# Two-expert slot blocks: 36 blocks of 128 tokens instead of 39 in a mixture-of-experts layer

**Trace summary.** One profiled execution on the slowest core, in us unless ns is written; L12 is line 12 of the kernel. 1 busy time (PEld: TensorE's weight loads), 2 busy tenths in 40 slices (PEclk: granted clock), 3 DMA queues, 4 the chain that ended last, 5 costly groups with the idle time before them and its releaser, 6 DMA issues.

```text
span 2185.7 us, 43684 instructions; the slowest of 8 cores (2173.0 to 2185.7 us)
## 1 busy us (share of the span) xinstructions
PE 1917.6 (88%) x17111; PEld 1355.8 (62%) x17111; DVE 1040.2 (48%) x2000; ACT 737.0 (34%) x1449; POOL 239.4 (11%) x353
## 2 busy tenths in 40 slices
PE   3898889997799989996999999999998999589960
PEld 2554347752368756995999989999996444234320
DVE  4877898467999522221222222222222555355644
ACT  1452149953279864332333323333332000000000
POOL 3002210000000000100111101010100000011105
PEclk8999999997999999998999999999999999899985
DMA  8873556688155597788787877887875578999998
GB/s 192 185 166 76 128 122 109 109 99 135 22 111 104 122 314 186 144 172 193 147 161 145 162 152 148 158 150 156 151 154 193 171 263 267 327 326 313 317 325 271
DMA packets 131160, 390.38 MB, mean 179 GB/s; under 512 B 13828, under 2 KB 48388, under 8 KB 123924
## 3 DMA queue, kind: packets, MB, share of 16 engines
q0 software_dynamic: 39024, 172.15, 44.9%
q1 hardware_dynamic: 67524, 142.56, 20.6%
q10 hardware_dynamic: 24416, 72.88, 9.9%
HBM read 449.63 MB, written 130.94 MB: 266 GB/s over the span
## 4 chain that ended last, share of the span: by engine, by line
PE 70%; DMA 14%; DVE 10%; issue 2%; ACT 2%; POOL 1%; SPq 0%; POOLq 0%; DVEq 0%; ACTq 0%
PE pp L767 32%; PE pp L797 12%; DVE cmx L1115 7%; DMA hq<-hid_d 5%; PE pp L628 4%; PE pp L541 4%; PE pp L615 3%; PE pp L589 3%; DMA hid_d<-hst 3%; PE pp L707 3%; PE pp L575 2%; DMA xt<-x 2%; PE pp L749 2%; DMA w<-w_b 1%; DMA out<-ya 1%
## 5 line engine op out<-in xcount | busy, mean ns | idle before, releaser
L767 PE MATMUL pp<-w,xgT 128*128 x6864 | 801.8, 273 | 1.0 <-DVE rs L1179 1.0
L767 PEld LDWEIGHTS pp<-w,xgT 128*128 128x128 bf16 x6864 | 655.3, 98 | 71.7 <-issue 1.5
L1189 DVE TENSOR_TENSOR hid<-sil,pp 128x256 bf16<-128x256 f32 (+1 forms) x440 | 182.1, 414 | 645.0 <-ACT sil L906 645.0
L797 PE MATMUL pp<-w,hq 128*128 x1716 | 386.9, 388 | 56.8 <-DMA hq<-hid_d 31.3
L1115 DVE TENSOR_REDUCE cmx<-pp 128x1 f32<-128x512 f32 (+3 forms) x640 | 350.2, 602 | 71.7 <-PE pp L589 38.8
L872 ACT ACTIVATE pt<-pp 128x512 bf16<-128x512 f32 (+3 forms) x640 | 300.2, 539 | 134.5 <-PE pp L631 83.7
L906 ACT ACTIVATE sil<-pp 128x256 f32<-128x256 f32 (+1 forms) x440 | 166.0, 378 | 530.2 <-PE pp L767 529.6
L797 PEld LDWEIGHTS pp<-w,hq 128*128 128x128 bf16 x1716 | 169.7, 100 | 273.7 <-issue 83.7
L589 PE MATMUL pp<-ka,qa 128*128 128x512 bf16 (+3 forms) x640 | 222.6, 364 | 46.1 <-DVE cmx L1115 29.5
L628 PE MATMUL pp<-qa,ka 128*128 128x128 bf16 x2176 | 217.2, 220 | 0.0
L1215 DVE TENSOR_TENSOR yac<-yac,pp 128x512 f32<-128x512 f32 x234 | 158.1, 686 | 112.8 <-PE pp L797 111.1
(11 more groups left out here) (117 smaller groups left out, 1192.8 us busy)
## 6 DMA issues: line engine op xcount, KB each, us to landing
w<-w_l POOLq DMA_DIRECT2D x176, 512.0 KB, 16.8
w_b<-w_l POOLq DMA_DIRECT2D x44, 1024.0 KB, 11.2
w<-w_b ACTq DMA_DIRECT2D x34, 1024.0 KB
hid_d<-hst SPq DMA_DIRECT2D x110, 256.0 KB, 10.6
hq<-hid_d SPq DMA_DIRECT2D x36, 768.0 KB
hq<-hid_d SPq DMA_DIRECT2D x36, 640.0 KB
y_d<-yac ACTq DMA_DIRECT2D x18, 1024.0 KB, 21.9
w<-w_b SPq DMA_DIRECT2D x10, 1024.0 KB
```

The source lines that it names most:

```text
L767: r = e.matmul(pp[:, po:po + 256], xgT[:, k * SLOTS + i * 128:k * SLOTS + (i + 1) * 128], w12[c % 2][k][:, bass.ds(v, 256)], start=k == 0, ...
L797: r = e.matmul(pp[:, bank * 512:(bank + 1) * 512], hq[n_quad % 3][:, ho:ho + 128], w3[s % 2][c][:, bass.ds(v, 512)], start=c == 0, stop=c ...
L1189: e.tensor_tensor(hid[n % 4][:].rearrange("p (j s) -> p j s", j=2)[:, 0:w, :], sil[n % 2][:].rearrange("p (j s) -> p j s", j=2)[:, 0:w, :] ...
```

**Timings so far.**

| what | value |
|---|---|
| profiled execution, time | 2187.62 us |
| its span, slowest core (fastest 2173.0) | 2185.7 us |
| PE busy | 1917.6 us, 88% |
| PE weight loads (PEld) busy | 1355.8 us, 62% |
| DVE busy | 1040.2 us, 48% |
| ACT busy | 737.0 us, 34% |
| chain that ended last: PE / DMA / DVE | 70% / 14% / 10% |
| first-stage matmuls (L767), share of that chain | 32% |
| second-stage matmuls (L797), share of that chain | 12% |
| bytes moved by DMA | 390.38 MB, mean 179 GB/s |
| granted TensorE clock, mean over the cores | 0.953 to 0.960 |

**Computes.**

```python
gate_logits = jnp.einsum('bsd,ed->bse', x, Wg)
top_v, top_i = jax.lax.top_k(gate_logits, 2)
mask = jnp.any(top_i[..., :, None] == jnp.arange(8), axis=-2)
gating = jax.nn.softmax(jnp.where(mask, gate_logits, -jnp.inf), axis=-1)
h1 = jnp.einsum('bsd,ehd->bseh', x, W1)      # hidden size 2730
h2 = jnp.einsum('bsd,ehd->bseh', x, W2)
hidden = jax.nn.silu(h1) * h2
expert_out = jnp.einsum('bseh,edh->bsed', hidden, W3)
return jnp.einsum('bsed,bse->bsd', expert_out, gating)
```

**Change tried.** There are 36 blocks: 28 full ones of one expert, and 8 whose two halves of 64 slots belong to two experts. Block 28+ex has in its upper half tokens of expert ex; its lower half is the table's. An expert's tokens are cut into units of 64: its first 64 go to the upper half of block 28+ex, pairs of the further units fill full blocks, and a unit left over goes to a lower half, as do full blocks over 28. The routing computes this with more DVE operations, and the constants change with it. In the expert stages a block of halves takes, for each full matmul, two matmuls of 64 stationary columns each, which write PSUM partitions 0 to 63 and 64 to 127. The number of pairs of blocks in a chunk falls from 20 (the last with one block) to 18, the number of groups of 4 blocks from 10 to 9.

```diff
-NBLK = 39
+NFULL = 28
+NBLK = NFULL + 8
 SLOTS = NBLK * 128
-NPAIR = 20
+NPAIR = NBLK // 2
 NGRP = 5
...
-NQUAD = 10
+NQUAD = 9
...
 def combine_at(tb):
-    return 12 + tb * 9
+    return 12 + tb * 8
+
+
+def group_end(g):
+    return (g // NGRP) * NPAIR + min((g % NGRP + 1) * 4, NPAIR)
 
 
...
                     for k in range(KC):
-                        r = e.matmul(pp[:, po:po + 256],
-                                     xgT[:, k * SLOTS + i * 128:k * SLOTS + (i + 1) * 128],
+                        xo = k * SLOTS + i * 128
+                        if i < NFULL:
+                            r = e.matmul(pp[:, po:po + 256], xgT[:, xo:xo + 128],
+                                         w12[c % 2][k][:, bass.ds(v, 256)],
+                                         start=k == 0, stop=k == KC - 1)
+                        else:
+                            e.matmul(pp[0:64, po:po + 256], xgT[:, xo:xo + 64],
                                      w12[c % 2][k][:, bass.ds(v, 256)],
                                      start=k == 0, stop=k == KC - 1)
+                            ex = i - NFULL
+                            r = e.matmul(pp[64:128, po:po + 256], xgT[:, xo + 64:xo + 128],
+                                         w12[c % 2][k][:, ex * 256:(ex + 1) * 256],
+                                         start=k == 0, stop=k == KC - 1)
...
                             for c in range(c1 - c0):
                                 ho = c * 512 + (i % 4) * 128
-                                r = e.matmul(pp[:, bank * 512:(bank + 1) * 512],
-                                             hq[n_quad % 3][:, ho:ho + 128],
+                                ps = pp[:, bank * 512:(bank + 1) * 512]
+                                if i < NFULL:
+                                    r = e.matmul(ps, hq[n_quad % 3][:, ho:ho + 128],
+                                                 w3[s % 2][c][:, bass.ds(v, 512)],
+                                                 start=c == 0, stop=c == c1 - c0 - 1)
+                                else:
+                                    e.matmul(ps[0:64, :], hq[n_quad % 3][:, ho:ho + 64],
                                              w3[s % 2][c][:, bass.ds(v, 512)],
                                              start=c == 0, stop=c == c1 - c0 - 1)
+                                    ex = i - NFULL
+                                    r = e.matmul(ps[64:128, :], hq[n_quad % 3][:, ho + 64:ho + 128],
+                                                 w3[s % 2][c][:, ex * 512:(ex + 1) * 512],
+                                                 start=c == 0, stop=c == c1 - c0 - 1)
...
-                e.wait_ge(p_tp, g * 4 + 4)
+                e.wait_ge(p_tp, group_end(g))
...
-                if n % 4 == 1 and n >= 5:
-                    evict(n // 4 - 1)
+                if n_ev < HCH * NGRP and n - 1 == group_end(n_ev):
+                    evict(n_ev)
+                    n_ev += 1
...
-                cmp, st8 = rt[6], rt[7]
...
-                ce = cmp[:, 0:128].rearrange("p (e j) -> p e j", j=16)
-                step(e.tensor_tensor(ce, rank[:, 128:136].unsqueeze(2).to_broadcast([128, 8, 16]),
-                                     rcs[:, 128:256].rearrange("p (e j) -> p e j", j=16), ALU.is_gt))
-                step(e.reduce_sum(st8[:, 0:8], ce, axis=AX.X))
-                e.memset(st8[:, 24:32], 1.0)
-                step(e.memset(st8[:, 32:40], 0.0))
-                step(e.tensor_tensor_scan(st8[:, 8:16], st8[:, 24:32], st8[:, 0:8], 0.0, ALU.mult, ALU.add))
-                step(e.tensor_tensor(st8[:, 16:24], st8[:, 8:16], st8[:, 0:8], ALU.subtract))
-                step(e.scalar_tensor_tensor(be(8), st8[:, 16:24].unsqueeze(1).to_broadcast([128, NB, 8]),
-                                            128.0, rankv, ALU.mult, ALU.add))
-                e.tensor_tensor(be(4), oh1, be(8), ALU.mult)
-                step(e.tensor_tensor(be(3), oh2, be(8), ALU.mult))
-                e.reduce_sum(rt[5][:, 48:64], be(4), axis=AX.X)
-                step(e.reduce_sum(rt[5][:, 64:80], be(3), axis=AX.X))
-                e.tensor_copy(slots[:], rt[5][:, 48:80]).then_inc(v_rt, 1)
-                step(e.memset(gt[0:1, :], 0.0))
+
+                def col(i, w=8):
+                    return st8[:, i * 8:i * 8 + w]
+
+                def each(a):
+                    return a.unsqueeze(1).to_broadcast([128, NB, 8])
+
+                units, fulls, odd, f_in, o_in, f_ex, o_ex = [col(i) for i in range(7)]
+                ones, limit, a_off, b_off, ab_off = [col(i) for i in range(7, 12)]
+                spill, spill_o, spill_2 = col(12, 1), col(13, 1), col(14, 1)
+                ov = over[:].rearrange("p (e j) -> p e j", j=32)
+                step(e.tensor_tensor(ov, rank[:, 128:136].unsqueeze(2).to_broadcast([128, 8, 32]),
+                                     rcs[:, 128:160].unsqueeze(1).to_broadcast([128, 8, 32]), ALU.is_gt))
+                e.memset(ones, 1.0)
+                e.reduce_sum(units, ov, axis=AX.X)
+                step(e.reduce_sum(fulls, ov[:, :, 1::2], axis=AX.X))
+                step(e.scalar_tensor_tensor(odd, fulls, -2.0, units, ALU.mult, ALU.add))
+                step(e.tensor_tensor_scan(f_in, ones, fulls, 0.0, ALU.mult, ALU.add))
+                step(e.tensor_tensor_scan(o_in, ones, odd, 0.0, ALU.mult, ALU.add))
+                step(e.tensor_tensor(f_ex, f_in, fulls, ALU.subtract))
+                step(e.tensor_tensor(o_ex, o_in, odd, ALU.subtract))
+                step(e.tensor_scalar(spill, f_in[:, 7:8], -float(NFULL), 0.0, ALU.add, ALU.max))
+                step(e.tensor_scalar(spill_2, spill, 2.0, None, ALU.mult))
+                step(e.tensor_scalar(spill_o, spill, 128.0, NFULL * 128.0 - 64.0, ALU.mult, ALU.add))
+                step(e.tensor_scalar(b_off, o_ex, 64.0, None, ALU.mult))
+                step(e.tensor_scalar(b_off, b_off, spill_o, None, ALU.add))
+                step(e.scalar_tensor_tensor(b_off, fulls, -128.0, b_off, ALU.mult, ALU.add))
+                step(e.tensor_scalar(a_off, f_ex, 128.0, -64.0, ALU.mult, ALU.add))
+                step(e.tensor_scalar(limit, fulls, 128.0, 64.0, ALU.mult, ALU.add))
+                step(e.tensor_tensor(ab_off, b_off, a_off, ALU.subtract))
+                pos, tb, tc = be(0), be(3), be(4)
+                step(e.tensor_tensor(pos, rankv, each(a_off), ALU.add))
+                step(e.tensor_tensor(tb, rankv, each(limit), ALU.is_ge))
+                step(e.tensor_tensor(tb, tb, each(ab_off), ALU.mult))
+                step(e.tensor_tensor(pos, pos, tb, ALU.add))
+                step(e.tensor_tensor(tc, rankv, each(rcs[:, 160:168]), ALU.add))
+                step(e.tensor_tensor(tc, tc, pos, ALU.subtract))
+                step(e.scalar_tensor_tensor(tc, rankv, 64.0, tc, ALU.is_lt, ALU.mult))
+                step(e.tensor_tensor(pos, pos, tc, ALU.add))
+                e.tensor_tensor(tc, oh1, pos, ALU.mult)
+                step(e.tensor_tensor(tb, oh2, pos, ALU.mult))
+                e.reduce_sum(rt[5][:, 48:64], tc, axis=AX.X)
+                step(e.reduce_sum(rt[5][:, 64:80], tb, axis=AX.X))
+                sl, acc = rt[5][:, 48:80], rt[5][:, 80:112]
+                step(e.tensor_scalar(acc, sl, NFULL * 128.0 + 64.0, None, ALU.is_ge))
+                for j in range(2, 8):
+                    step(e.scalar_tensor_tensor(acc, sl, NFULL * 128.0 + 64.0 * j, acc, ALU.is_ge, ALU.add))
+                step(e.scalar_tensor_tensor(sl, acc, 64.0, sl, ALU.mult, ALU.add))
+                step(e.tensor_scalar(acc, sl, 0.0, 100000.0, ALU.is_lt, ALU.mult))
+                step(e.tensor_tensor(sl, sl, acc, ALU.add))
+                e.tensor_copy(slots[:], sl).then_inc(v_rt, 1)
+                g1, g2, k2, c2 = gt[0:1, 0:NBLK], gt[0:1, 40:48], gt[0:1, 48:56], gt[0:1, 56:64]
+                step(e.memset(gt[0:1, 0:48], 0.0))
+                step(e.tensor_scalar(k2, rcs[0:1, 204:212], spill_2[0:1, :], None, ALU.subtract))
+                step(e.tensor_scalar(c2, rcs[0:1, 204:212], spill_2[0:1, :], None, ALU.is_lt))
                 for ex in range(1, E):
-                    step(e.scalar_tensor_tensor(gt[0:1, 0:NBLK], rcs[0:1, 256:256 + NBLK], st8[0:1, 16 + ex:17 + ex],
-                                                gt[0:1, 0:NBLK], ALU.is_ge, ALU.add))
-                e.tensor_scalar(tab[0:1, 0:NBLK], gt[0:1, 0:NBLK], 256.0, None, ALU.mult).then_inc(v_rt, 1)
+                    e.scalar_tensor_tensor(g1, rcs[0:1, 168:168 + NBLK], f_ex[0:1, ex:ex + 1], g1,
+                                           ALU.is_ge, ALU.add)
+                    step(e.scalar_tensor_tensor(g2, k2, o_ex[0:1, ex:ex + 1], g2, ALU.is_ge, ALU.add))
+                step(e.tensor_tensor(gt[0:1, NFULL:NBLK], gt[0:1, NFULL:NBLK], g2, ALU.subtract))
+                step(e.tensor_tensor(gt[0:1, NFULL:NBLK], gt[0:1, NFULL:NBLK], c2, ALU.mult))
+                step(e.tensor_tensor(gt[0:1, NFULL:NBLK], gt[0:1, NFULL:NBLK], g2, ALU.add))
```

(29 more changed lines are left out.)

**Forecast.** TensorE was taken to bound stage one, TensorE and DMA together stage two. Terms -63 - 20 + 8 + 5 = -70 us gave 2117 us, range 2095 to 2210, reaching up for a partial overlap.

**Effect.** Run time went down by 2.6%.

The changed kernel is faster: ratio 0.9741 to the kernel before, 95% interval 0.9705 to 0.9777. Two executions took 2130.36 and 2137.26 us, against a median of 2186.57 us before.

The account below looks back on a forecast made before the run.

Parts of the forecast that it names:

- Stage one, 66 block steps fewer: First expert stage's matmuls: 3 of 39 blocks fewer in 22 chunks, 66 steps of 0.96 us, 63 us less.
- Entering and leaving the 64-column form: Around the transposes in each chunk: going into and out of the paired form may cost something; 5 us allowed, unpriced.
- Stage two: Second expert stage: 24 steps fewer, 34 us if all TensorE's, but weights and final gathers stay; estimated 20 us less.
- Routing: Ahead of the attention's maxima: some 40 more short DVE operations of 0.07 to 0.29 us, with gaps, 8 us more.
- The assumption that the halves overlap: Expert stages: a pair of 64-column matmuls in distinct column groups takes the time of one full matmul.
- The rival: Expert stages: halves run in sequence, 44 units instead of 39, about 2345 us; slower by over 1% had chance 0.20.

**Why the prediction was right, and where a term was off.**

The direction, the mechanism and the range held: 2117 us was forecast within 2095 to 2210, and 2130 and 2137 us came. The main cause of the gain is that three of 39 blocks are gone and that the two 64-column matmuls of a pair, which write different PSUM partitions (0 to 63 and 64 to 127, two column groups), run at the same time, so that a block of two experts takes hardly more than a block of one. With one full matmul in place of each pair, the kernel took 0.9672 of the time before; the changed kernel took 0.9741. With both halves written to partitions 0 to 63, one half's matmuls behind the other's, nothing overlapped: cores 4 to 7, at a granted clock of 0.962, took 2309 us in the mean, against 2178 on the same cores before the change.

In what follows, stage one runs from the first matmul of the first expert stage to the first of the second, stage two from there to its last; times are means of the eight cores where nothing else is said.

- *Stage one, 66 block steps fewer, forecast -63 us.* With the block count alone (one full matmul for each pair) it became 59 us shorter (821.1 to 762.0). The forecast divided the whole stage by its block steps, 0.96 us each, and so counted waits as steps. Where nothing waits, two blocks come round in 1.86 us, 0.93 us each: 66 steps are 61 us, and waits stay, such as one of TensorE for DVE, 20.4 us long before and 18.3 after.
- *Entering and leaving the 64-column form, forecast +5 us.* This is the term that was mis-sized: it cost 18.6 us in stage one (762.0 to 780.6). The forecast had no row for it. Each change between the full and the 64-column form costs TensorE about 0.105 us, and each of 22 chunks has 8 of them, 6 by the three transposes between half blocks and 2 by entering and leaving the half blocks: 8 x 22 x 0.105 = 18.5 us. Writing the three transposes between half blocks as 64-column pairs, which takes 6 of the 8 away, gave back 14.1 us. Writing the transposes among the full blocks so adds 26 and cost 58.8 us; so the change of form costs, not the 64-column transpose. The Trainium skill, "TensorEngine Tiling (Array Packing)", Key Properties, says that changing the tiling mode drains the engine; a pause of 0.1 us at each change fits this, and no row shows what the engine does in it.
- *Stage two, forecast -20 us.* It was -20.3: -24.2 by the block count (438.4 to 414.2) and +3.9 with the pairs, of which some 2 us may be scatter. It kept its waits for DMA, as assumed: on the slowest core TensorE waited 50 us in all for DMA before and 50 us after.
- *Routing, forecast +8 us.* The routing on DVE grew from 5.9 to 15.2 us, and stage one starts 7.7 us later, and 8.0 to 10.5 us later in four further kernels with this routing. The term was right. The attention's matmuls wait for maxima that DVE computes behind the routing; the longest such wait there was 0.4 us before and is 8.5 us now.
- *The end, not in the forecast, -6 us.* The stretch after the last matmul went from 67.9 to 61.7 us. Four further kernels with 36 blocks have it too (61.6 to 62.3); what in it became shorter was not followed up.
- *The assumption that the halves overlap,* for which the forecast had no row: the halves of a pair start within 10 ns of each other, and the next pair starts 0.11 us later, as after one full matmul. The Trainium skill, "TensorE: Matmul & The Clock Gate", Packing small matmuls, says that several small matmuls at different tile positions run concurrently in the array, and the trace agrees.
- *The rival, about 2345 us if the halves run one after the other.* The size was nearly right: 2309 us on cores 4 to 7 when it was forced. On those cores stage one then took 925.0 us against 821.5 before the change, +103.5 where the forecast had +106 less some transposes; stage two 464.6 against 437.1, +27.5 of a possible 57. Part of stage two is waiting for DMA anyway, which may be why; it was not tested.

The stretches sum to +7.7 - 40.5 - 20.3 - 6.2 = -59.3 us, 11 short of the forecast's -70: it allowed 14 us too little for the changes of form in stage one and took 4 us too much for the blocks there, against 6 us at the end that it did not have. So part of the closeness of 2117 us is luck: the 6 us at the end covered nearly half of what the changes of form cost beyond the allowance.

**What to carry to other kernels.**

Two 64-column matmuls on different column groups took the time of one full matmul here (0.11 us with 256 moving columns, 0.21 us with 512), so padding to 128 rows can be filled with another group's work, at the price of a matmul more per pair. The two halves should alternate: with one half's eight matmuls behind the other's, stage one was 40 us longer, and with both on one column group each took a slot of its own and the kernel was 6% slower than before the change. Count the changes of form before doing it: each cost 0.1 us here, and a small full-width matmul or transpose between two column-tiled ones brings two of them. Write the small one in the same form, or keep the column-tiled work together: with the three transposes between half blocks written as 64-column pairs the whole kernel took 0.9682 of the time before, where the changed kernel took 0.9741.

**What the runs showed of the hardware that was not expected.**

Program order need not be kept between column groups. With eight matmuls on one column group followed by eight on the other, the ninth in the program started at 1208.90 us and the sixth only at 1209.01 us. The reach was about four matmuls: this order, which costs 152 us in stage one (an estimate: 0.108 us for each pair) if nothing overlaps, cost 40. The Trainium skill, "TensorE: Matmul & The Clock Gate", Packing small matmuls, says that matmuls start and end strictly in program order; this trace shows otherwise for the starts across column groups, and the measurement decides.

A weight load of 64 columns is noted with 110 ns, one of 128 columns with 98 ns; the smaller was not the shorter. Two of them ran side by side under the matmuls, and the pairs still started 0.11 us apart, so it cost nothing here.
